# Weighing the gathered rows of a graph attention layer: one broadcast multiply of a group, or a multiply for each tile and head

## The chip, the cores and the metric

The kernel runs on one core of a Trainium2 chip. The metric is the device time of one execution in microseconds (us), lower is better. A core has a matrix engine (TensorE, PE in the profile), a vector engine (VectorE, DVE), a scalar engine (ScalarE, ACT), a general engine (GpSimd, POOL) and a queue engine (SyncE, SP). Each runs its own program in order, and they wait for each other through semaphores.

## The reference

Four graph layers run one after the other on 6250 nodes of 96 features and 100,000 edges. Only the last one matters here: three rounds of graph attention with 4 heads of 24 features.

```python
def _gat_layer(x, src, dst, W, a_src, a_dst, b):
    h = (x @ W).reshape(N, H, C)                     # H = 4 heads, C = 24
    alpha_s = jnp.einsum('nhc,hc->nh', h, a_src)
    alpha_d = jnp.einsum('nhc,hc->nh', h, a_dst)
    e = jax.nn.leaky_relu(alpha_s[src] + alpha_d[dst], NEG_SLOPE)
    m = jax.ops.segment_max(e, dst, num_segments=N)
    ...
    ex = jnp.exp(e - m[dst])
    den = jax.ops.segment_sum(ex, dst, num_segments=N)
    alpha = ex / (den[dst] + 1e-16)
    msg = h[src] * alpha[:, :, None]                 # each head's 24 features by one weight
    out = jax.ops.segment_sum(msg, dst, num_segments=N)
    return out.reshape(N, H * C) + b
for l in range(W.shape[0]):                          # 3 rounds
    x = jax.nn.relu(_gat_layer(x, src, dst, W[l], att_src[l], att_dst[l], bias[l]))
```

## The kernel before

**Tiles.** The edges are sorted by destination and laid out in tiles of 128, one edge on each partition. U = 8 tiles are a group, BG = 4 groups (32 tiles) are a batch, and a round of attention runs over 52 batches, so there are 156 batches and 624 groups in the three rounds. A slot of the buffer `G` holds one group: 128 partitions x 8 tiles x 100 floats, of which 96 are the source node's features (4 heads x 24) and 4 are its scores, later replaced by the weights. `G` has 8 slots, so two batches ("halves" in the code): one is filled while the other is used. The two batches of a loop iteration are written out in the code and take turns with the halves.

**GpSimd** (`attention_rows`) fills the slots. For each group it waits until TensorE has read what stood in the slot (`seg_done`), and issues 8 indirect DMAs through `row_of` (L473), each of which fetches 128 rows of `attention_table` by the indices in `sb_NOW`. That is 32 a batch and 4992 in all.

**VectorE** does for each batch, in this order, in `batch`:
- `tail`: the end of the softmax arithmetic on a 128x128 array of logits. It asks ScalarE for the exponentials (`exps`, L654 to L658, the weights go to `sb_WB` with one column for each tile and head), waits for them (L1671), and rescales one block of the accumulator (L1680, L1682);
- `sources` (L1550): copies the indices of a later batch to `sb_NOW`;
- `weigh` (L1688) of groups 0, 1 and 2 of the batch: multiplies the rows in `G` by the weights; then the first of the 32 `adds` (L1711), which add TensorE's sums of one tile to the accumulator; then `weigh` of group 3 and seven more adds;
- `head` of the next batch: waits until the four groups of the other half have landed (L1596), and runs segmented maxima through scans (L1600 to L1639), with the other adds in between and four questions to TensorE (transposes and broadcasts through `psD`, L949 to L955).

**TensorE** multiplies each tile by a one-hot matrix of its destinations as soon as its group is weighed (`rows_ready`, sums at L805, which come twice for each fp32 product in the records), and in between turns the one-hots of the next batch (L928), computes its logits (L940) and answers VectorE. **ScalarE** builds the one-hots (L582, L586) and copies results out of PSUM.

There is no scheduler: each engine's order is that of the code, and only the semaphores tie them together. Of the four weighings only the groups' sums on TensorE depend directly, through `rows_ready`. None of the multiplies waits for another.

Of the kernel before, what the change touches and what calls it, by code (L numbers as in the profile page):

```python
# [5 lines left out]
def gnn_kernel(nc, x, src, dst, edge_attr_32, edge_attr_96, L0_W1, L0_b1, L0_W2, L0_b2, L0_eps,  # L6
# [14 lines left out]
    ALU, ACT, AX = mybir.AluOpType, mybir.ActivationFunctionType, mybir.AxisListType  # L21
# [4 lines left out]
    P = 128  # L26
    N, D = x.shape
    E = src.shape[0]
    DE = edge_attr_32.shape[1]
    LAYERS, HEADS, C = L3_att_src.shape  # L30
# [7 lines left out]
    U = 8  # L38
# [8 lines left out]
    BG = BT // U  # L47
# [23 lines left out]
    with ctx:  # L71
        def sb(name, shape, dt=f32):
            return ctx.enter_context(nc.sbuf_tensor("sb_" + name, shape, dt))

        def sem(name):
            return ctx.enter_context(nc.semaphore(name))
# [25 lines left out]
        G = sb("G", [P, 8, U, WT])  # L102
# [4 lines left out]
        WB = sb("WB", [P, BT, HEADS])  # L107
# [127 lines left out]
        SEM = {n: sem(n) for n in NAMES}  # L235
# [778 lines left out]
        def _(dve):  # L1014
            done = [0]
            v = nc.vector
# [39 lines left out]
            part = (slice(0, EP), slice(0, EF))  # L1056
# [51 lines left out]
            for c in range(4):  # L1108
                part = slice(c * quarter, (c + 1) * quarter)
# [105 lines left out]
            for c in range(0, STEPS, 512):  # L1215
                n = min(512, STEPS - c)
                part = slice(c, c + n)
# [205 lines left out]
            rows = H[:, 0:NB, :]  # L1423
# [97 lines left out]
            for l in range(LAYERS):  # L1521
# [161 lines left out]
                    assert (lanes.steps, lanes.asks) == (LANE_STEPS, LANE_ASKS)  # L1683

                def weigh(slot):
                    rows = G[:, slot, :, 0:D].rearrange("p k (h c) -> p k h c", h=HEADS)
                    w = WB[:, slot % BG * U:(slot % BG + 1) * U, :]
                    v.tensor_tensor(rows, rows, w.unsqueeze(3).broadcast_to([P, U, HEADS, C]), ALU.mult)\  # L1688
                     .then_inc(SEM["rows_ready"], 1)

                class Adds:

# [22 lines left out]
                def batch(it, half, more=True, last=False):  # L1715
                    tail(it, half)
                    if not last:

                        sources(it + 1, half)
                    adds = Adds(it, half)  # L1720

                    weigh(BG * half)
                    weigh(BG * half + 1)
                    weigh(BG * half + 2)
                    adds(1)
                    weigh(BG * half + 3)
                    adds(7)
                    if more:
                        head(it + half, 1 - half, adds)
                    adds(BT - adds.tile)  # L1730
# [10 lines left out]
                for h in range(HEADS):  # L1741
                    part = ACC[:, :, h * C:(h + 1) * C]
# [31 lines left out]
```

## Time and profile before

| | |
|---|---|
| median of 3 executions | 13038.89 us (13037.01 to 13051.4) |
| the profiled execution | 13050.73 us, its span 13048.9 us |
| granted TensorE clock, mean over the span | 0.677 of full speed |
| the three attention rounds | from about 6419 us to the end of the span |
| L1688 (weighing) | 624 instructions of 128x768, 568.3 us busy |
| L473 (gathering, attention) | 4992 instructions, 4867.2 us busy |

A row of a group of instructions names the line, the engine, the operation, the output and its inputs, the shapes and the number; then the busy time in us and the mean length of one in ns; then how long the engine sat idle just before them and what ended that. "issue" means that the profile shows nothing that it waited for. VectorE's instructions overlap: the next one starts while the last one is still draining, so the distance from start to start is shorter than the length of one. A timeline row merges equal neighbours and gives their number.

### The profile page before, as it was taken

The numbers are of one execution on the slowest core, as the hardware profiler recorded it, in microseconds if no ns is written. First come the engines' busy times: TensorE is split into PE (matmuls) and PEld (weight loads), VectorE is DVE, ScalarE is ACT, GpSimd is POOL, SyncE is SP. The second block draws the span as 40 slices with busy tenths as digits, with TensorE's granted clock in tenths as the row PEclk, the third lists the DMA queues.
The fourth block names the chain that finished last, engine by engine and source line by source line (L and its number), as shares of the span: only waits on it lengthen the run. The fifth ranks groups of instructions, "written<-read, shape, count | busy, mean of one in ns | idle before, by whom it ended". The sixth has DMA issues, their size and how long they took to land.

```text
span 13048.9 us, 190375 instructions
## 1 busy us (share of the span) xinstructions
PE 7046.8 (54%) x40965; PEld 6126.3 (47%) x40966; DVE 4911.0 (38%) x15549; ACT 4885.5 (37%) x12334; POOL 8198.0 (63%) x8473
## 2 busy tenths in 40 slices
PE   0577300375555555999555555545555554555555
PEld 0467300264444444777445444445555554555554
DVE  8544200123333334122444444444444444444444
ACT  0577300014444442000244444434444443444443
POOL 1777777407777773000377777757777775777775
PEclk9555555686666765999666666666666666666666
DMA  8233100352222221776222222212222211222221
GB/s 273 56 81 81 34 0 0 97 161 53 52 53 53 52 53 21 246 232 212 72 40 41 41 40 41 40 36 41 41 40 41 41 38 39 41 40 41 41 41 39
DMA packets 1066840, 875.22 MB, mean 67 GB/s; under 512 B 696806, under 2 KB 811718, under 8 KB 1066336
## 3 DMA queue, kind: packets, MB, share of 16 engines
q0 software_dynamic: 266624, 340.04, 13.7%
q1 hardware_dynamic: 718000, 450.62, 12.7%
q10 hardware_dynamic: 81744, 80.28, 1.9%
q14 instruction: 422, 3.46, 0.1%
q8 instruction: 50, 0.82, 0.0%
HBM read 776.46 MB, written 95.30 MB: 67 GB/s over the span
## 4 chain that ended last, share of the span: by engine, by line
POOL 29%; PE 29%; issue 17%; DVE 11%; ACT 6%; DMA 5%; DVEq 2%; ACTq 1%; POOLq 0%; SPq 0%
POOL sb_G L473 17%; POOL edge_counts L520 13%; PE sums L805 11%; PE sums L824 4%; ACT sb_H L582 4%; DMA sb_G<-attention_table,sb_NOW 3%; DMA sb_G<-feature_table,sb_NOW 2%; PE psA L928 2%; DVE sb_ACC L1307 2%; PE psB L928 1%; PE psC L940 1%; PE psA L824 1%; PE psB L824 1%; DVEq L315 1%; PE psD L824 1%
## 5 line engine op out<-in xcount | busy, mean ns | idle before, releaser
L473 POOL DMA_INDIRECT sb_G<-attention_table,sb_NOW x4992 | 4867.2, 975 | 1574.8 <-issue 1468.8
L805 PE MATMUL sums<-sb_G,sb_HOT 128*128 128x100 f32 (+2 forms) x16640 | 3320.3, 382 | 691.3 <-DVE sb_G L1688 355.7
L805 PEld LDWEIGHTS sums<-sb_G,sb_HOT 128*128 128x128 f32 x16640 | 3232.5, 296 | 882.1 <-issue 515.5
L520 POOL DMA_INDIRECT edge_counts<-sb_HOT,sb_G x1650 | 1646.4, 998 | 599.5 <-issue 502.7
L473 POOL DMA_INDIRECT sb_G<-feature_table,sb_NOW x1664 | 1570.1, 944 | 572.5 <-issue 476.6
L1711 DVE TENSOR_TENSOR sb_ACC<-sb_ACC,sums 128x100 f32 x4992 | 1275.9, 256 | 1261.0 <-PE sums L805 650.4
L582 ACT ACTIVATE sb_H<-sb_iota_row,sb_H 128x128 f32<-128x128 f32 x4992 | 1525.5, 388 | 79.1 <-DVE sb_H L1546 35.0
L1307 DVE TENSOR_TENSOR sb_ACC<-sb_ACC,sums 128x97 f32 (+1 forms) x3328 | 849.7, 255 | 813.7 <-PE sums L805 372.5
L582 ACT ACTIVATE sb_HOT<-sb_iota_row,sb_HOT 128x128 f32<-128x128 f32 x3328 | 1014.4, 388 | 284.3 <-PE sums L805 276.0
L824 PE MATMUL psA<-sb_HOT,sb_G 128*128 128x288 bf16 x1372 | 391.1, 290 | 1054.5 <-DVE sb_HOT L1427 1048.8
L512 POOL COPY sb_HOT<-sb_H 128x384 f32 (+1 forms) x104 | 54.1, 523 | 1425.5 <-DVE sb_H L1491 1068.1
L643 ACT ACTIVATE sb_EA<-psA 128x512 bf16<-128x512 f32 x624 | 367.1, 588 | 1493.3 <-PE psB L928 1493.3
L881 PE MATMUL psB<-sb_WE,sb_EA 128*128 128x384 f32 x416 | 341.8, 925 | 887.2 <-DVE sb_G L1446 886.7
L648 ACT ACTIVATE sb_EA<-psC 128x96 f32<-128x96 f32 x624 | 156.7, 251 | 1764.2 <-PE psC L940 1614.8
L957 PE MATMUL psD<-sb_lone,sb_HOT 1*128 1x4 f32 x312 | 91.0, 360 | 1314.8 <-DVE sb_lone L1671 1314.8
L957 PEld LDWEIGHTS psD<-sb_lone,sb_HOT 1*128 1x128 f32 x312 | 77.4, 306 | 1329.2 <-DVE sb_lone L1671 1329.2
L586 ACT ACTIVATE sb_HOT<-sb_H 128x1024 f32<-128x1024 f32 x624 | 659.1, 1056 | 19.7
L824 PEld LDWEIGHTS psA<-sb_HOT,sb_G 128*128 128x128 f16 x1372 | 136.0, 99 | 1091.5 <-issue 1049.0
L928 PE MATMUL psA<-sb_ident,sb_HOT 128*128 128x128 f32 x2496 | 565.8, 370 | 74.4 <-ACT sb_HOT L586 67.0
L824 PE MATMUL sums<-sb_HOT,sb_G 128*128 128x288 bf16 x4704 | 580.7, 286 | 1.2 <-PE psB L824 1.2
L1688 DVE TENSOR_TENSOR sb_G<-sb_G,sb_WB 128x768 f32<-128x768 f32 x624 | 568.3, 952 | 0.0
L1446 DVE TENSOR_TENSOR sb_G<-sb_G,psB 128x384 f32<-128x384 f32 x208 | 115.2, 554 | 1187.7 <-DMA sb_G<-feature_table,sb_NOW 1187.7
(372 smaller groups left out, 9975.3 us busy)
## 6 DMA issues: line engine op xcount, KB each, us to landing
sb_G<-edge_counts SPq DMA_DIRECT2D x1152, 256.0 KB, 3.3
sb_G<-in_edge_attr_dram SPq DMA_DIRECT2D x1664, 48.0 KB
sb_G<-attention_table,sb_NOW POOLq DMA_INDIRECT x4992, 2.5
edge_counts<-sb_LW ACTq DMA_DIRECT2D x12, 6272.0 KB, 43.6
sb_EA<-in_edge_attr_dram SPq DMA_DIRECT2D x1664, 16.0 KB
sb_G<-feature_table,sb_NOW POOLq DMA_INDIRECT x1664
edge_counts<-sb_HOT,sb_G POOLq DMA_INDIRECT x1650
sb_G<-edge_counts SPq DMA_DIRECT2D x144, 128.0 KB, 2.6
```

What stands on the lines that cost most here:

```text
L473: pool.indirect_dma_start(to, None, rows, bass.IndirectOffsetOnAxis(ap=index, axis=0)).then_inc(landed, 16)
L520: pool.indirect_dma_start(every_count, bass.IndirectOffsetOnAxis(ap=slot_of[:, f:f + 1], axis=0), tally[:, f:f + 1], None).then_inc(scatte ...
L582: last = nc.scalar.activation(apart[place][:, c, :], iota_row[:, :], ACT.Abs, bias=REL_neg[place][:, ds(k + c, 1)])
L586: nc.scalar.activation(HOT[:, to, :, :], apart[place], ACT.Relu, bias=1.0, scale=-1.0)\
L643: nc.scalar.activation(ST[:, 0:4, :], psA[:, :].rearrange("p (a b) -> p a b", a=4), ACT.Copy)
L805: last = nc.tensor.matmul(bank[:, k // 4, k % 4 * width:(k % 4 + 1) * width], HOT[:, hot, k, :], G[:, slot, k, 0:width], start=True, stop= ...
L824: last = nc.tensor.matmul(bank[:, 0:PARTS * D], ring[:, slot, r, q * P:(q + 1) * P], row_parts[:, s, :, :].rearrange("p t d -> p (t d)"), ...
L881: nc.tensor.matmul((psB, psC)[q][:, 0:4 * D], EA[:, half, U * DE + q * P:U * DE + (q + 1) * P], WE[:, :, :].rearrange("p a b -> p (a b)"), ...
L928: last = nc.tensor.transpose((psA, psB)[k // 4][:, k % 4 * P:(k % 4 + 1) * P], HOT[:, slot, k, :], ident[:, :])
L1307: v.tensor_tensor(to, to, sums[n % 2][:, k // 4, k % 4 * width:(k % 4 + 1) * width], ALU.add)\
L1688: v.tensor_tensor(rows, rows, w.unsqueeze(3).broadcast_to([P, U, HEADS, C]), ALU.mult)\
L1711: v.tensor_tensor(to, to, sums[group % 2][:, k % U // 4, k % 4 * WT:(k % 4 + 1) * WT], ALU.add)\
```

## The change

In `weigh`, one multiply of a whole group with the weights broadcast over 24 columns is replaced by 32 multiplies, one for each tile k and head h. Each takes 24 columns of `G` in place and one column of `sb_WB` as a scalar of each partition (`tensor_scalar` with a pointer). The semaphore is incremented by the last of the 32. Nothing else is changed. The line numbers behind it move by one.

```diff
                 def weigh(slot):
-                    rows = G[:, slot, :, 0:D].rearrange("p k (h c) -> p k h c", h=HEADS)
-                    w = WB[:, slot % BG * U:(slot % BG + 1) * U, :]
-                    v.tensor_tensor(rows, rows, w.unsqueeze(3).broadcast_to([P, U, HEADS, C]), ALU.mult)\
-                     .then_inc(SEM["rows_ready"], 1)
+                    for k in range(U):
+                        for h in range(HEADS):
+                            part = G[:, slot, k, h * C:(h + 1) * C]
+                            last = v.tensor_scalar(part, part, WB[:, slot % BG * U + k, h:h + 1], None, ALU.mult)
+                    last.then_inc(SEM["rows_ready"], 1)
```

On VectorE, in the attention loop, from the copy of the indices to the second add of the batch, the program stood so before:

```order
L1550 COPY sb_NOW<-sb_IDX 128x32
L1688 TENSOR_TENSOR sb_G<-sb_G,sb_WB 128x8x96 x3
L315 TENSOR_LOAD sb_EB
L1702 REGISTER_ALU
L1705 REGISTER_ALU
L1711 ISA
L1711 TENSOR_TENSOR sb_ACC<-sb_ACC,sums 128x100
L1688 TENSOR_TENSOR sb_G<-sb_G,sb_WB 128x8x96
```

And so with the change (ISA is a wait on a semaphore):

```order
L1550 COPY sb_NOW<-sb_IDX 128x32
L1689 TENSOR_SCALAR sb_G<-sb_G,sb_WB 128x24 x96
L315 TENSOR_LOAD sb_EB
L1703 REGISTER_ALU
L1706 REGISTER_ALU
L1712 ISA
L1712 TENSOR_TENSOR sb_ACC<-sb_ACC,sums 128x100
L1689 TENSOR_SCALAR sb_G<-sb_G,sb_WB 128x24 x32
```

Three instructions became 96 and one became 32, with no wait between them. The programs of the other engines are the same.

## Rows read from the trace of the kernel before

**Rows 1.** The page's first part: span, busy time, share and instructions of each engine.

```profile
span 13048.9 us, 190375 instructions
PE 7046.8 (54%) x40965; PEld 6126.3 (47%) x40966; DVE 4911.0 (38%) x15549; ACT 4885.5 (37%) x12334; POOL 8198.0 (63%) x8473
```

**Rows 2.** The page's costliest groups: gathers in attention, gathers in the layer L1, the weighing.

```profile
L473 POOL DMA_INDIRECT sb_G<-attention_table,sb_NOW x4992 | 4867.2, 975 | 1574.8 <-issue 1468.8
...
L473 POOL DMA_INDIRECT sb_G<-feature_table,sb_NOW x1664 | 1570.1, 944 | 572.5 <-issue 476.6
...
L1688 DVE TENSOR_TENSOR sb_G<-sb_G,sb_WB 128x768 f32<-128x768 f32 x624 | 568.3, 952 | 0.0
```

**Rows 3.** Timeline of GpSimd in attention: start us, us, and idle before.

```profile
9010.40 1.68 POOL L473 DMA_INDIRECT sb_G<-attention_table,sb_NOW  x1 [0.30 <-issue]
9012.38 1.43 POOL L473 DMA_INDIRECT sb_G<-attention_table,sb_NOW  x1 [0.30 <-issue]
...
9031.59 1.09 POOL L473 DMA_INDIRECT sb_G<-attention_table,sb_NOW  x1 [0.30 <-issue]
```

**Rows 4.** Timeline of VectorE over the same batch.

```profile
9010.22 0.18 DVE L1550 COPY sb_NOW<-sb_IDX 128x32 int32 x1
9010.31 2.69 DVE L1688 TENSOR_TENSOR sb_G<-sb_G,sb_WB 128x768 f32<-128x768 f32 x3
9015.36 0.26 DVE L1711 TENSOR_TENSOR sb_ACC<-sb_ACC,sums 128x100 f32 x1 [2.36 <-PE sums L805]
9015.54 0.95 DVE L1688 TENSOR_TENSOR sb_G<-sb_G,sb_WB 128x768 f32<-128x768 f32 x1
9016.41 2.65 DVE L1711 TENSOR_TENSOR sb_ACC<-sb_ACC,sums 128x100 f32 x7
9023.14 0.29 DVE L1596 TENSOR_TENSOR sb_SB<-sb_G,sb_OUT 128x128 f32<-128x128 f32 x1 [4.08 <-DMA sb_G<-attention_table,sb_NOW]
...
9025.62 0.29 DVE L1609 TENSOR_SCALAR sb_LW<-sb_ident,sb_LW 128x128 f32<-128x128 f32 x1
9025.83 1.06 DVE L1711 TENSOR_TENSOR sb_ACC<-sb_ACC,sums 128x100 f32 x3
...
9032.06 0.28 DVE L1629 TENSOR_SCALAR sb_LW<-sb_ident,sb_LW 128x128 f32<-128x128 f32 x1
```

**Rows 5.** Line L1688 from 8650 to 10760 us: least, median, most ns, first and last start.

```profile
L1688 DVE TENSOR_TENSOR sb_G<-sb_G,sb_WB x204: 943/951/1000, 8665.7 to 10735.0; 128x768 f32<-128x768 f32 x102
```

**Rows 6.** VectorE's waits from 8600 to 10600 us: in total, times, longest.

```profile
DVE sb_SB L1596 <- DMA sb_G<-attention_table,sb_NOW: 243.0, 48, 36.5
DVE sb_ACC L1711 <- PE sums L805: 206.0, 94, 2.7
...
DVE sb_ACC L1711 <- issue: 46.9, 94, 0.6
```

**Rows 7.** Timeline of TensorE: the batch's first sums.

```profile
9011.40 3.73 PE L805 MATMUL sums<-sb_G,sb_HOT 128*128 128x100 f32 x16 [2.26 <-DVE sb_G L1688]
```

**Rows 8.** Lines L1609 and L1600 over the whole span, as in rows 5.

```profile
L1609 DVE TENSOR_SCALAR sb_LW<-sb_ident,sb_LW x156: 278/281/309, 6420.0 to 12980.1; 128x128 f32<-128x128 f32 x156
...
L1600 DVE TENSOR_SCALAR sb_LW<-sb_ident,sb_lone x156: 219/371/454, 6419.0 to 12978.4; 128x4 f32<-128x4 f32 x156
```

**Rows 9.** Timeline at two heads: the gather that was under way, and VectorE.

```profile
8654.06 0.94 POOL L473 DMA_INDIRECT sb_G<-attention_table,sb_NOW  x1 [0.31 <-issue]
...
8654.37 0.20 DVE L1599 COPY sb_cut_now<-sb_CUT 128x129 bf16<-128x129 bf16 x1
8654.48 0.22 DVE L1600 TENSOR_SCALAR sb_LW<-sb_ident,sb_lone 128x4 f32<-128x4 f32 x1
...
8138.74 0.94 POOL L473 DMA_INDIRECT sb_G<-attention_table,sb_NOW  x1 [0.30 <-issue]
...
8139.27 0.44 DVE L1599 COPY sb_cut_now<-sb_CUT 128x129 bf16 x1
8139.37 0.34 DVE L1600 TENSOR_SCALAR sb_LW<-sb_ident,sb_lone 128x4 f32<-128x4 f32 x1
```

## The prediction, made before the change was run

> **What bounds the kernel now.** I read the page's first parts, then the timeline of one attention batch engine by engine, then the waits of the engine that the change touches. No engine is busy all the time: GpSimd leads with 63% [rows 1], and that understates it. In attention its gathers come one after another with 0.30 us between them and never a longer gap: 975 + 1574.8/4992 = 975 + 315 = 1290 ns each, 32 for a batch, so 41.3 us [rows 2, 3]. The batches have the same pace: the first weighing starts at 8665.7 and the last of the 51st batch at 10735.0; less the 5.2 us from a batch's first to its last weighing (9010.31 to 15.54), that is 2064.1/50 = 41.3 us [rows 4, 5]. So GpSimd's gathers set the pace. VectorE shows the other side: at the head of each batch it waits for the gathers to land, 4.08 us in the batch shown, and (243.0 - 36.5)/47 = 4.4 us on average, the first batch of the round left out [rows 4, 6]. Behind the three weighings it waits another 2.4 us for TensorE's first sums [rows 4]. These two waits are all the slack that VectorE has where the change adds work; what follows in the head and the tail is a chain of questions and answers that starts with L1596 and moves with it.
>
> **What goes.** Four multiplies a batch. They start 0.87 us apart (2.69 us for three of 0.95), so 3.5 us of VectorE's time. They also held up gathers: the two beside the run of three took 1.68 and 1.43 us [rows 3, 4]. Over all batches a gather is 975 ns in attention against 944 in layer L1, where nothing is weighed; 31 x 32 = 1.0 us a batch that GpSimd could win back [rows 2].
>
> **What comes.** 128 instructions a batch, 19,968 in all, on 24 columns with a scalar read from memory. No row shows this shape. The nearest with such a scalar is L1609 on 128 columns: 281 ns long, and the add behind it starts 0.21 us after it (9025.62 to 25.83) [rows 4, 8]. L1600 has the same kind of scalar and 4 columns: 219 ns at least [rows 8]. Between 4 and 128 columns lie 62 ns, so half a nanosecond a column, and 24 columns are 10 ns more than 4: 230 ns long. What counts is the distance from start to start. L1609's is 70 ns less than its length; 230 less 70 to 90 (the copy of 129 columns starts its successor 0.11 us after its own start, 0.09 before its end [rows 9]) gives 0.14 to 0.16 us. I take 0.15: 128 x 0.15 = 19.2 us a batch. The bounds are the full 0.23 us, if each waits until the one in front has drained, and 0.085 us, if the scalar costs nothing in a row of equals (the copy of 32 columns starts its successor 0.09 us later [rows 4]).
>
> **What GpSimd adds.** Half a nanosecond a column is twice the rate of the multiply that goes (0.87 us for 768), and such instructions meet the gathers. A copy and a scalar multiply that started 0.3 us after a gather's start took 0.20 and 0.22 us; at 0.53 us after a start they took 0.44 and 0.34 [rows 9]. So somewhere in the middle of each gather VectorE stands still for about 0.24 us. How many gathers run beside the weighing? Slot 0 of a half is free again when the first group is weighed (32 x 0.15 = 4.8 us) and summed (3.73 us) [rows 7], 8.6 us after the start; from there GpSimd runs without a gap. Of some 26 us from the first weighing to the next head, 17 lie beside gathers, 3 to 4 of them in the adds: 13 us, some 12 stops, 3 us. I take 3.2.
>
> The Trainium skill (SBUF — State Buffer, Who interferes with whom) says that a scalar multiply in a two-port mode and GpSimd's descriptor writing exclude each other, and that whoever comes first keeps the ports for its whole instruction. The trace agrees for VectorE's side with the 0.44 us in place of 0.20 [rows 9]. For the other side, L1629 at 9032.06, 0.47 us after a gather's start, made that gather 1.09 us in place of 0.94 [rows 3, 4]: one short instruction costs a gather 0.15 us. That GpSimd gets in between instructions at all is seen in the run of three multiplies, which overlap by 0.08 us: the gather beside them ended at 9012.08, before the run did.
>
> **The sum.** A batch after is 41.3 - 3.5 (the multiplies) - 4.4 (landing) - 2.4 (first sums, which are ready long before) + 0.5 (the eight block numbers, loaded by L315 ahead of the first add, once hidden in that wait; 46.9/94 us [rows 6]) = 31.5 us of VectorE's own chain, + 19.2 + 3.2 = 53.9 us. GpSimd needs 32 x 1.25 = 40 us, with 0.15 us more for each of some 12 gathers 41.8, and starts at 8.6: it is done well before. So VectorE's chain sets the pace. 53.9 - 41.3 = 12.6 us a batch, x 156 = 1966. 13048.9 + 1966 = 15015 of span. The profiled execution was 13050.73 us, 2 above its span and 12 above the median, so 15015 - 10 = 15,005 us as a median.
>
> What is queued behind the weighing on VectorE: its adds, which nobody waits for but TensorE's sums two groups on (slack: the sums of group 2 wait for the head anyway), and the head, for which TensorE and ScalarE wait. I cost the rest of the head and tail at no change. TensorE's granted clock is 0.677 on average; with less work to a batch it may stay low for more of it, and lengthen the answers by a us or so, which the range takes in.
>
> **The rivals.**
>
> *GpSimd is starved.* The weighing runs back to back; if GpSimd gets no turn in it, 40 us of gathers and 19.2 us of weighing add up: 59.2 us, +17.9 x 156 = +2790, 15,830. For it: each gather can lose 0.15 us to a single short instruction [rows 3, 4], and 96 follow each other. Against it: the gather that ended inside the run of three. 0.13.
>
> *The scalar is read ahead.* At 0.085 us the weighing is 10.9 us with 8 stops of 0.24, 1.9: 31.5 + 12.8 = 44.3, +3.0 x 156 = +470, 13,510. For it: the copies' 0.09 to 0.10 us. Against it: L1609's 0.21 us, which holds 67 ns of columns and 144 of something else. 0.09.
>
> A sentence of the Trainium skill points the same way (VectorE: DVE Perf Modes, The TRN2 errata): 58 cycles and half the columns from SBUF to SBUF, (58 + 12)/0.96 = 73 ns as an estimate, 128 of which are 9.3 us. By it the batch would be 40.8 us and the stops, near no change: it is the lower end of this rival and shares its chance. L1609 by the same rule would be 127 ns, and its rows say 0.28 us of length and 0.21 from start to start, so the trace does not bear it out.
>
> *Nothing overlaps.* At 0.23 us the weighing is 29.4 us with some 19 stops, 4.5: 65.4 us, +24.1 x 156 = +3760, 16,800. For it: the 454 ns at most of L1600 behind a copy without a wait. Against it: L1609's successor. 0.07.
>
> *Faster.* GpSimd stays the bound, and the gathers shake off the old multiplies: 32 x 1.25 = 40.0 us, -1.3 x 156 = -200, 12,840. It needs 128 s plus the stops to stay below 8.5 us, so s below 0.066 us even without a stop. The point from which the change costs nothing is 9.8 us, 0.077 us each. Speaking for it is only that copies without a scalar come near it, with 0.09 us for 32 columns [rows 4]; against it, that no row with a scalar in memory starts its successor under 0.2 us. 0.03, and 0.02 for a landing within 0.2%.
>
> **How the numbers follow.** The likeliest case has 0.66 and its own range 14,400 to 15,600 (s from 0.13 to 0.17 us, stops 2 to 5 us). With the starved GpSimd that is 0.79. From 13,950 to 16,100 these two are held with the inner part of the neighbours (s up to 0.19, or down to 0.11). A difference below about 0.2% can't be told from none here. Faster 0.03, same 0.02, slower 0.95: all cases but the last two end on that side.
>
> **What the profile of after would show.** L1689 x19968, 230 ns at the median with a tail to 450, starts 0.15 us apart; L1596's wait for the landing gone from all but a round's first batches; L1712's wait for the first sums gone; GpSimd with gaps that end on TensorE's sums; batches 54 us apart. Wrong if L1596 still waits for its landing (then GpSimd is the bound, starved if its gathers average over 1.5 us), or if the starts are 0.09 or 0.23 us apart.

## The result, and the profile after

The changed kernel takes 14280.18 us (median of 8 runs, 14278.7 to 14296.65) against 13051.04 before (8 runs): 1.0947 times as long, 95% interval 1.0935 to 1.0959. The forecast was slower, 15,005 us, with a range from 13,950 to 16,100. The time lies in the range, but below the 14,400 that was given as the lower end of the likeliest case: 1229 us were lost where 1954 were forecast. The mean granted TensorE clock was 0.661 of full speed over the span, against 0.677 before.

The page of after, its first part and the groups that answer to [rows 1, 2]:

```profile
span 14291.0 us, 209719 instructions
PE 7071.2 (49%) x40965; PEld 6158.1 (43%) x40966; DVE 7188.8 (50%) x34893; ACT 4883.8 (34%) x12334; POOL 8050.8 (56%) x8473
...
L473 POOL DMA_INDIRECT sb_G<-attention_table,sb_NOW x4992 | 4720.3, 946 | 2872.8 <-issue 1429.0
...
L1689 DVE TENSOR_SCALAR sb_G<-sb_G,sb_WB 128x24 f32<-128x24 f32 x19968 | 2882.5, 240 | 0.1
```

GpSimd's idle time ahead of a gather went from 1574.8 us to 2872.8, though each gather became shorter, 946 ns in place of 975. It has turned from the engine that is waited for into one that waits. Its timeline at a weighing, which answers to [rows 3]:

```profile
9545.43 0.94 POOL L473 DMA_INDIRECT sb_G<-attention_table,sb_NOW  x1 [0.30 <-issue]
9555.00 0.94 POOL L473 DMA_INDIRECT sb_G<-attention_table,sb_NOW  x1 [8.63 <-PE sums L805]
...
9558.75 0.94 POOL L473 DMA_INDIRECT sb_G<-attention_table,sb_NOW  x1 [0.30 <-issue]
9560.00 0.96 POOL L473 DMA_INDIRECT sb_G<-attention_table,sb_NOW  x1 [0.30 <-issue]
```

The gap of 8.63 us ends on TensorE's sums, which free the slot. Beside the multiplies a gather takes 0.94 to 0.96 us, as it does without them. VectorE over the same batch, which answers to [rows 4]:

```profile
9545.55 0.17 DVE L1550 COPY sb_NOW<-sb_IDX 128x32 int32 x1
9545.63 13.75 DVE L1689 TENSOR_SCALAR sb_G<-sb_G,sb_WB 128x24 f32<-128x24 f32 x96
9559.30 0.25 DVE L1712 TENSOR_TENSOR sb_ACC<-sb_ACC,sums 128x100 f32 x1
9559.47 4.69 DVE L1689 TENSOR_SCALAR sb_G<-sb_G,sb_WB 128x24 f32<-128x24 f32 x32
9564.08 2.64 DVE L1712 TENSOR_TENSOR sb_ACC<-sb_ACC,sums 128x100 f32 x7
9567.24 0.29 DVE L1596 TENSOR_TENSOR sb_SB<-sb_G,sb_OUT 128x128 f32<-128x128 f32 x1 [0.51 <-issue]
```

The wait for the landing is gone (4.08 us in the batch before, now 0.51 marked as issue), and so is the wait for the first sums ahead of the add. The run of 96 takes 13.75 us; less the 0.23 us of the last one, its 95 distances from start to start are 0.142 us each.

VectorE's waits from 9200 to 11200 us (in total, times, longest), and GpSimd's, against [rows 6]:

```profile
DVE sb_lone L1671 <- ACT sb_lone L658: 177.1, 41, 5.2
DVE sb_LW L1613 <- PE psD L951: 115.7, 41, 3.3
DVE sb_ACC L1712 <- PE sums L805: 68.4, 41, 1.9
```

```profile
POOL sb_G L473 <- PE sums L805: 389.1, 73, 10.0
```

L1596 no longer waits for a landing there, and the waits for sums fell from 94, two a batch, to 41, one a batch: the one behind the weighing has left. GpSimd now waits 389.1/41 = 9.5 us a batch. The 2882.5 us that L1689 is busy on the page are 18.5 us a batch over all 156.

### The profile page after: what moved, and what is told of

It is laid out like the page before. It is cut to its first block, busy times and chain, and to the rows that moved or that the text cites. A ratio compares the mean times of both kernels' runs of the same rounds, so it can differ in the third digit from the quotient of the medians.

```text
span 14291.0 us, 209719 instructions
## 1 busy us (share of the span) xinstructions
PE 7071.2 (49%) x40965; PEld 6158.1 (43%) x40966; DVE 7188.8 (50%) x34893; ACT 4883.8 (34%) x12334; POOL 8050.8 (56%) x8473
## 4 chain that ended last, share of the span: by engine, by line
DVE 30%; PE 25%; POOL 19%; issue 13%; ACT 7%; DVEq 3%; DMA 2%; ACTq 1%; POOLq 0%; SPq 0%
DVE sb_G L1689 19%; POOL edge_counts L520 12%; POOL sb_G L473 8%; PE sums L805 7%; PE sums L824 4%; ACT sb_H L582 4%; DVE sb_ACC L1712 2%; DMA sb_G<-feature_table,sb_NOW 2%; PE psA L928 2%; DVE sb_ACC L1307 2%; PE psC L940 2%; PE psB L928 1%; DVEq L315 1%; PE psA L824 1%; PE psB L824 1%
## 5 line engine op out<-in xcount | busy, mean ns | idle before, releaser
L473 POOL DMA_INDIRECT sb_G<-attention_table,sb_NOW x4992 | 4720.3, 946 | 2872.8 <-issue 1429.0
L805 PE MATMUL sums<-sb_G,sb_HOT 128*128 128x100 f32 (+2 forms) x16640 | 3382.6, 388 | 1269.3 <-DVE sb_G L1689 924.4
L805 PEld LDWEIGHTS sums<-sb_G,sb_HOT 128*128 128x128 f32 x16640 | 3295.7, 301 | 1463.2 <-issue 1079.4
L1689 DVE TENSOR_SCALAR sb_G<-sb_G,sb_WB 128x24 f32<-128x24 f32 x19968 | 2882.5, 240 | 0.1
L949 PE MATMUL psD<-sb_ident,sb_SB 128*128 128x128 f32 x156 | 74.2, 475 | 1315.2 <-DVE sb_SB L1596 1315.2
L949 PEld LDWEIGHTS psD<-sb_ident,sb_SB 128*128 128x128 f32 x156 | 28.4, 182 | 1351.5 <-DVE sb_SB L1596 1351.5
```

The costliest lines, as they stand in the source:

```text
L473: pool.indirect_dma_start(to, None, rows, bass.IndirectOffsetOnAxis(ap=index, axis=0)).then_inc(landed, 16)
L805: last = nc.tensor.matmul(bank[:, k // 4, k % 4 * width:(k % 4 + 1) * width], HOT[:, hot, k, :], G[:, slot, k, 0:width], start=True, stop= ...
L1689: last = v.tensor_scalar(part, part, WB[:, slot % BG * U + k, h:h + 1], None, ALU.mult)
```

## The experiments

The theory after the result: a batch takes as long as the longer of two loops, GpSimd's 32 gathers (41.2 us before, 1.25 us each undisturbed, so 40.0 at least) and VectorE's own chain, about 30.6 us plus the weighing. That chain is an estimate from the two traces: a batch of after takes 41.2 + (14291.0 - 13048.9)/156 = 49.2 us, and less the 18.3 us of weighing in the batch shown (9545.63 to 9559.30 and 9559.47 to 9564.08) some 30.9 are left; the expectations take 30.6. The rivals are that every short multiply costs, by hindering GpSimd, and that the number of instructions sets their pace and not the scalar.

**How much weighing fits into the slack.** Three kernels use the short multiplies for the last one, two or three groups of each batch:

```diff
                 def weigh(slot):
+                    if slot % BG >= BG - 1:        # BG - 2, BG - 3 in the others
+                        for k in range(U):
+                            for h in range(HEADS):
+                                ...
+                        last.then_inc(SEM["rows_ready"], 1)
+                        return
                     rows = G[:, slot, :, 0:D].rearrange("p k (h c) -> p k h c", h=HEADS)
```

Expected of one group: 

> Only the batch's last group is weighed tile by tile and head by head (32 short multiplies), the first three groups as before. Slack theory: VectorE's chain is about 30.6 us plus 4.5 for this group, 2.6 for the others and the 2.4 us wait for the first sums, 40.1 us, still under GpSimd's 41.2 us, so the time stays: 13,000 to 13,100 us, and the wait for the landing shrinks from 4.4 to about 1 us. Rival (every short multiply costs, by holding up GpSimd or TensorE's sums, with no threshold): a quarter of the whole loss, 13,350 us.

Expected of two: 

> The last two groups are weighed in short multiplies. Slack theory: 30.6 + 2 x 4.5 + 2 x 0.87 = 41.4 us, at the edge of GpSimd's 41.2: 13,050 to 13,200 us. Rival (proportional): half of the loss, 13,660 us.

Expected of three: 

> The last three groups are weighed in short multiplies. Slack theory: 30.6 + 3 x 4.54 + 0.87 = 45.1 us a batch, 3.9 more than before, x 156 = +610: 13,660 us (13,550 to 13,750). Rival (proportional): three quarters of the loss, 13,970 us.

| short multiplies in | median us | ratio to before | interval |
|---|---|---|---|
| no group | 13045.72 | | |
| 1 | 13056.21 | 1.0005 | 0.9995 to 1.0015 |
| 2 | 13144.24 | 1.0073 | 1.0056 to 1.0089 |
| 3 | 13728.65 | 1.0519 | 1.0502 to 1.0537 |
| all 4 | 14280.18 | 1.0947 | 1.0935 to 1.0959 |

The first row is the kernel before, run beside the next three; the ratio of the last row is to 13051.04.

The first quarter costs nothing that can be measured, the second 88 us, the third 584 and the fourth 552. All three kernels lie in the range expected of them. That is a threshold, and the proportional rival (13,350, 13,660 and 13,970) is out. The third and the fourth group cost 568 us each on average, about 3.6 us a batch (568/156), which is what its own time gives: 32 x 0.142 less 0.87 = 3.7. Where the slack went is in VectorE's waits from 8700 to 10700 us. Before, with one group, and with two:

```profile
DVE sb_ACC L1711 <- PE sums L805: 215.4, 98, 2.7
...
DVE sb_SB L1596 <- DMA sb_G<-attention_table,sb_NOW: 194.0, 48, 5.4
```

```profile
DVE sb_ACC L1718 <- PE sums L805: 202.0, 98, 2.4
...
DVE sb_SB L1596 <- DMA sb_G<-attention_table,sb_NOW: 47.6, 25, 2.9
```

```profile
DVE sb_ACC L1718 <- PE sums L805: 75.3, 47, 2.0
...
DVE sb_SB L1596 <- DMA sb_G<-attention_table,sb_NOW: 52.0, 2, 36.5
```

With one group the landing is still waited for, in about every other batch, 1.0 us on average (47.6/49). With two, the 2 waits left are those of a round's first two batches (36.5 and 15.5 us), and the wait for the first sums has gone as well: 47 waits where 98 stood. From there nothing is left to absorb.

**What sets the 0.142 us.** Two kernels keep the 128 instructions on 24 columns and change where the factor comes from. The first leaves the weights out of the messages:

```diff
-last = v.tensor_scalar(part, part, WB[:, slot % BG * U + k, h:h + 1], None, ALU.mult)
+last = v.tensor_scalar(part, part, 0.5, None, ALU.mult)                                 # constant
+last = v.tensor_tensor(part, part, WB[:, slot % BG * U + k, h:h + 1].broadcast_to([P, C]), ALU.mult)  # tensor
```

Expected of the constant: 

> As the changed kernel, but each of the 128 short multiplies takes the constant 0.5 in place of the weight, so no scalar is read from memory (the weights are left out of the sums). Pointer theory (the read scalar sets the distance of 0.142 us): starts 0.08 us apart, 10.2 us a batch, and with so little between two instructions the stops for GpSimd are no longer absorbed, 0.5 to 2 us: 41.3 to 43 us a batch, 13,060 to 13,350 us. Rival (any short instruction takes 0.14 us to issue): 14,280 us as the changed kernel.

Expected of the second tensor: 

> As the changed kernel, but each of the 128 multiplies on 24 columns takes its weight as a second tensor, broadcast over the columns. Same number of instructions, no scalar, one column a cycle in place of two. Pointer theory: 0.067 + 24/0.96 ns = 0.092 us apart, 11.8 us a batch, 42.4 us and some hindrance with GpSimd: 13,230 to 13,450 us. Rival (the number of instructions sets the pace): 14,280 us or more.

A third multiplies a whole tile's 96 columns by one scalar, and leaves out the weights of three of the four heads:

```diff
+                    for k in range(U):
+                        part = G[:, slot, k, 0:D]
+                        last = v.tensor_scalar(part, part, WB[:, slot % BG * U + k, 0:1], None, ALU.mult)
```

Expected: 

> Each tile's 96 columns are multiplied by the weight of head 0 as the scalar, 8 instructions a group, 32 a batch (the weights of the other heads are left out). If the scalar's cost adds to the columns, the starts are 0.142 + 36/0.96 = 0.18 us apart; if the 0.142 us is a floor under which short ones hide, they stay at 0.142. Either way VectorE's chain is 30.6 + 5.8 or 4.5 us, under GpSimd's: no slower than before. If the broadcast multiplies were what held up the gathers, GpSimd gains 1.0 us a batch: 12,880 us; if the two-port multiplies hold them up as much, 13,050 us.

The constant takes 13045.46 us (1.000, interval 0.9991 to 1.001), the short tensor 13352.22 (1.0232, 1.0214 to 1.0249), the whole tile 12916.86 (0.9901, 0.9884 to 0.9917). Timelines of VectorE, one weighing of each in this order:

```profile
9035.10 8.04 DVE L1689 TENSOR_SCALAR sb_G<-sb_G 128x24 f32<-128x24 f32 x96
9043.10 0.26 DVE L1712 TENSOR_TENSOR sb_ACC<-sb_ACC,sums 128x100 f32 x1
9043.27 2.84 DVE L1689 TENSOR_SCALAR sb_G<-sb_G 128x24 f32<-128x24 f32 x32
```

```profile
9016.90 9.26 DVE L1689 TENSOR_TENSOR sb_G<-sb_G,sb_WB 128x24 f32<-128x24 f32 x96
9026.08 0.24 DVE L1712 TENSOR_TENSOR sb_ACC<-sb_ACC,sums 128x100 f32 x1
```

```profile
9040.43 4.38 DVE L1688 TENSOR_SCALAR sb_G<-sb_G,sb_WB 128x96 f32<-128x96 f32 x24
```

Less the length of the last one (0.17, 0.17 and 0.26 us), the distances are 7.87/95 = 0.083, 9.09/95 = 0.096 and 4.12/23 = 0.179 us. So the number of instructions is not what sets 0.142: without the scalar from memory the same number runs at 0.083 and the loss is gone. Reading the scalar costs 0.06 us of pace, and it adds to the time of the columns: 72 columns more, at the half nanosecond a column that the prediction read from L1600 and L1609, are 36 ns, and 0.179 - 0.142 is 37. The constant came out 15 us under its range: 30.6 and 128 x 0.083 = 10.6 are 41.2 us, the pace of before. That it is level with before is a coincidence. Its gathers take 948 ns, not 975, and its L1596 has no wait for a landing from 8700 to 10700 us: VectorE's chain sets the pace there, and happens to be as long as GpSimd's gathers were before. The short tensor lies in its range. The whole tile, 32 x 0.179 = 5.7 us, leaves VectorE below GpSimd, and GpSimd is rid of the broadcast multiplies: the kernel is 1% faster than before, 12,917 us where 12,880 were expected of this case, with gathers of 947 ns.

The Trainium skill (VectorE: DVE Perf Modes, The TRN2 errata) gives VectorE 58 cycles and, in a mode of two columns a cycle, half the columns, 73 ns as an estimate for this shape. The multiply by a constant comes near it with 0.083 us; the one by a scalar from memory takes 0.142, twice that, and there the measurement decides.

**What held up the gathers before.** Here the weighing stays one multiply for a group, and only the place of the weights is changed:

```diff
+        WP = psD[:, 0:P].rearrange("p (t h) -> p t h", h=HEADS)
...
-                    nc.scalar.activation(WB[:, :, :], SB3, ACT.Exp)
+                    nc.scalar.activation(WP[:, :, :], SB3, ACT.Exp)
...
-                    w = WB[:, slot % BG * U:(slot % BG + 1) * U, :]
+                    w = WP[:, slot % BG * U:(slot % BG + 1) * U, :]
```

Expected: 

> The weighing is the one multiply of a group as before, but ScalarE writes the weights to PSUM (a part of psD that is unused then), so the multiply reads only one operand from SBUF. Theory: it is the second SBUF operand that holds up the gathers beside it (1.68 and 1.43 us in place of 0.94); without it a gather is 944 ns on average and a batch 40.0 to 40.2 us, about 1.0 us less, x 156: 12,880 us, faster than both kernels. Rival: any multiply of that length holds GpSimd up, 13,050 us. A second rival: reading PSUM makes the multiply slower, which the 4.4 us of slack hides.

It takes 12884.38 us, 0.9876 of before (0.986 to 0.9893), and is the fastest of all. The multiplies, and the gathers beside them on the page of this kernel:

```profile
9033.79 2.68 DVE L1689 TENSOR_TENSOR sb_G<-sb_G,psD 128x768 f32<-128x768 f32 x3
```

```profile
9033.03 0.94 POOL L474 DMA_INDIRECT sb_G<-attention_table,sb_NOW  x1 [0.30 <-issue]
9034.28 0.95 POOL L474 DMA_INDIRECT sb_G<-attention_table,sb_NOW  x1 [0.30 <-issue]
9035.53 0.94 POOL L474 DMA_INDIRECT sb_G<-attention_table,sb_NOW  x1 [0.30 <-issue]
```

```profile
L474 POOL DMA_INDIRECT sb_G<-attention_table,sb_NOW x4992 | 4716.6, 945 | 1574.2 <-issue 1490.3
```

The run of three is as long as before (2.68 against 2.69 us), so the multiply is no slower with an operand in PSUM. The gathers beside it are shorter: 0.94 and 0.95 us where 1.68 and 1.43 stood [rows 3]. 945 ns in place of 975, x 4992, are 150 us, and the span fell by 13048.9 - 12898.6 = 150.3. It was the second operand from SBUF that held GpSimd up, and not the length of the multiply by itself. Nearly all of it came from the run of three, not from the single multiply behind it: with the last group in short multiplies the gathers still take 975 ns on average, with the last two 958 and with the last three 947. The Trainium skill (SBUF — State Buffer, Who interferes with whom) says that a VectorE instruction with two SBUF inputs contends with a GpSimd instruction that reads SBUF. The gathers read their indices from `sb_NOW`, and the trace agrees, 975 against 945 ns.

## Why the prediction was right, and where it was wrong

Points as the prediction made them:

- **GpSimd sets the pace before, with 4.4 and 2.4 us of slack in VectorE.** Right. The kernels with one and two groups in short multiplies show the waits used up, first that for the landing, then that for the first sums. The 4.4 us were a little high as the wait of a usual batch: 243.0 holds a wait of 20.4 us at 8694.83, that of the round's second batch, and from 8700 us on it is 194.0/48 = 4.0.
- **The chain of VectorE takes over.** Right: the landing is not waited for any more, GpSimd waits on sums. The rest of head and tail at no change also held: from L1596 to the next weighing two neighbouring batches have 27.7 and 28.4 us before (9023.14 to 9050.86, 9063.78 to 9092.13), and 27.4 and 28.0 after (9567.24 to 9594.59, 9615.86 to 9643.89). The lower granted clock did not lengthen it.
- **0.15 us from start to start.** Near: 0.142, 1.0 us a batch less. The length is as forecast, 228 ns at the median, 489 at most. That the scalar from memory costs pace of its own was read from L1609's successor, and the constant shows it alone.
- **3.2 us of stops beside GpSimd.** Wrong, and the largest part of the miss. From the first multiply to the end of the last the batch above has 13.67 + 4.61 = 18.3 us, against 19.2 + 3.2. Of the 4.1 us between, 1.0 is the pace and 3.1 the stops, of which hardly anything is left. The number of stops was too high as well: the prediction's 13 us hold 10 gathers at 1.25 us and not 12, and 8 gathers start beside the multiplies in the batch shown (9555.00 to 9563.76). At 0.24 us each these would still be 1.9 us.
- **A gather loses 0.15 us to a short instruction.** Not seen beside these multiplies: 0.94 to 0.96 us each, 946 ns on average. It changed nothing in the sum.
- **0.5 us for loading the block numbers.** Wrong: the add starts at 9559.30, right behind the run. No time is lost to the load there. That it is done while the multiplies still run is an inference.
- **The sum.** 12.6 us a batch forecast, (14291.0 - 13048.9)/156 = 8.0 measured. 3.1 + 1.0 + 0.5 = 4.6 is the difference.

The step that failed is the turning of a longer instruction into a stop of the whole row. These are multiplies of the batch shown, beside gathers (least, median and most ns, first and last start), and behind them the 96 of the last batch, at 14229.42, where no gather is under way: the last one of the kernel started at 14185.94.

```profile
L1689 DVE TENSOR_SCALAR sb_G<-sb_G,sb_WB x32: 223/225/481, 9554.7 to 9559.2; 128x24 f32<-128x24 f32 x32
```

```profile
L1689 DVE TENSOR_SCALAR sb_G<-sb_G,sb_WB x96: 227/228/232, 14229.4 to 14242.9; 128x24 f32<-128x24 f32 x96
```

Single ones are held up by 0.25 us (481 against 225), about as [rows 9] had it, and without gathers none is (232 at most). But a whole weighing hardly changes. The last batch has:

```profile
14229.42 13.69 DVE L1689 TENSOR_SCALAR sb_G<-sb_G,sb_WB 128x24 f32<-128x24 f32 x96
...
14243.19 4.62 DVE L1689 TENSOR_SCALAR sb_G<-sb_G,sb_WB 128x24 f32<-128x24 f32 x32
```

Beside gathers it was 13.75 and 4.69 us. So the gathers cost the batch 0.06 + 0.07 = 0.13 us where 3.2 were forecast. An instruction that is held up ends late, and the row behind it makes up for it. [rows 9] said so already: L1600 started 0.10 to 0.11 us behind L1599 in both cases, blocked or not, and the prediction took what the length gained for a loss of pace. At 0.083 us, with the constant, it is 8.04 and 2.84 us beside gathers, and in the last batch, without them:

```profile
12973.58 7.89 DVE L1689 TENSOR_SCALAR sb_G<-sb_G 128x24 f32<-128x24 f32 x96
...
12981.55 2.69 DVE L1689 TENSOR_SCALAR sb_G<-sb_G 128x24 f32<-128x24 f32 x32
```

There the gathers cost 0.30 us a batch. Why the row can catch up (an instruction of 24 columns may need what it shares with GpSimd for a small part of its 0.142 us) is an inference; no run here takes it apart.

Of the rivals, the starved GpSimd is out: its gathers became shorter, 946 ns. That the scalar is read ahead (0.085 us) and that nothing overlaps (0.23) are out at 0.142. Faster would have needed less than 0.066 us each. With a constant and 0.083 us the kernel stood level with before, near the break-even of 0.077 that the prediction gave. The weights in PSUM come near what its faster rival had worked out for undisturbed gathers: 12,840 forecast, 12,884 measured.

## What to carry to other kernels

Splitting an instruction costs its count times the distance from start to start, less the slack of its engine; measure the slack first, as the waits that would vanish, and expect a threshold. Take the pace of a row of short instructions from start to start in the timeline, never from their lengths, and count a scalar read from memory as a cost of its own (0.06 us here). A single instruction that another engine makes longer is not yet a loss: look whether the next one starts later, or compare a whole run with one where the other engine is at rest. When GpSimd's gathers set the pace, look for a multiply with two SBUF operands beside them; moving one operand to PSUM gave 1.2% here.

## What the runs showed of the hardware that was not expected

- GpSimd's gathers hold single short multiplies up by 0.25 us and cost the run of them almost nothing: 128 take 13.75 and 4.69 us beside gathers, 13.69 and 4.62 without.
- Short multiplies with one tensor from SBUF hardly hold the gathers up: 946 ns on average with the scalar from memory, though there GpSimd waits through half of the weighing, and 948 with the constant, where it hardly waits. With 4 broadcast multiplies of 768 columns it was 975. 128 short multiplies with two SBUF tensors lie between, 958 ns:

```profile
L473 POOL DMA_INDIRECT sb_G<-attention_table,sb_NOW x4992 | 4784.2, 958 | 1925.2 <-issue 1465.9
```

- A scalar read from memory adds 0.06 us to the pace of a multiply on 24 columns (0.083 with a constant, 0.142 with the scalar); a second tensor of 24 columns in place of the constant adds 0.013.
